# Expert steps in units of two f, with two slots each

## The edit

Two values of f form a unit. `activate` writes both into the two halves of one PSUM bank, one gelu and one gated product of 512 elements per partition take both, and `mix` does both. Gelu results and gated ones have two slots of a unit each. The semaphores count units. VectorE does the product of a unit at its even f, TensorE mixes a unit at its even f and activates the unit after the next at its odd f. In pieces 13 and 14 of the gate stage a unit each is activated, so four f instead of two.

```diff
--- before.py
+++ after.py
@@ -48,6 +48,8 @@
 SUB = 16
 SUBS = GT // SUB
 SIDE = 2
+UNIT = 2
+UNITS = LOW // UNIT
 ROWS = GTILES * QH
 HITS = 2 * TOPK
 LOOKUPS = ROWS * TOPK // HITS
@@ -140,9 +142,10 @@
         iota_p = sb("iota_p", [CODES, NP, SIDE], F16)
         iota_f = sb("iota_f", [CODES, LOW, SIDE], F16)
         iota_c = sb("iota_c", [P, CAND, HITS], F16)
-        chunks = sb("chunks", [P, 5, GT])
-        act_h, gated = chunks[:, 0:2, :], chunks[:, 2:5, :]
-        silu = act_h
+        chunks = sb("chunks", [P, 4 * UNIT, GT])
+        act_h = chunks[:, 0:2 * UNIT, :].rearrange("p (s k) t -> p s k t", s=2)
+        gated = chunks[:, 2 * UNIT:4 * UNIT, :].rearrange("p (s k) t -> p s k t", s=2)
+        silu = chunks[:, 0:GTILES, :]
         fqT = chunks[:, 0:QH // 2, :]
         sc = sb("sc", [P, GTILES, QH, 2, KEYS])
         v_sc = sc[:, 0, :, :, :].rearrange("p h s k -> p (h s) k")
@@ -448,23 +451,24 @@
                     act.wait_ge(delta_psum, g * GTILES + j)
                 nc.scalar.copy(vT[:, :, :], pair[j][:, :].rearrange("p (k t) -> p k t", k=PAIRS)).then_inc(vT_taken, 1)
 
-            def gelu(g, f):
-                act.wait_ge(h_psum, g * LOW + f + 1)
-                if f >= 2:
-                    act.wait_ge(gated_ready, g * LOW + f - 1)
-                nc.scalar.activation(act_h[:, f % 2, :], pair[2][:, (f % 2) * 512:(f % 2) * 512 + GT], ACT.Gelu
-                                     ).then_inc(gelu_done, 1)
+            def gelu(g, s):
+                act.wait_ge(h_psum, g * UNITS + s + 1)
+                if s >= 2:
+                    act.wait_ge(gated_ready, g * UNITS + s - 1)
+                nc.scalar.activation(act_h[:, s % 2, :, :], pair[2][:, s % 2 * 512:s % 2 * 512 + UNIT * GT]
+                                     .rearrange("p (k t) -> p k t", t=GT), ACT.Gelu).then_inc(gelu_done, 1)
 
             def activate(g, follows):
                 for f in range(2, LOW):
-                    gelu(g, f)
+                    if f % UNIT == 0 and f + UNIT < LOW:
+                        gelu(g, f // UNIT + 1)
                     if f - 2 in TURN_AT:
                         take_values(g, TURN_AT.index(f - 2))
                     if follows and f == EXP_AT:
                         exponentiate(g + 1)
 
             def gate_products(g):
-                act.wait_ge(mixed, g * LOW + LOW)
+                act.wait_ge(mixed, g * UNITS + UNITS)
                 for j in range(GTILES):
                     nc.scalar.activation(silu[:, j, :], pair[3][:, j * 512:j * 512 + E], ACT.Silu).then_inc(silu_done, 1)
 
@@ -792,11 +796,13 @@
 
                     if f == 0:
                         dve.wait_ge(gates_taken, g * SUBS + SUBS)
-                    dve.wait_ge(gelu_done, g * LOW + f + 1)
-                    if f >= 3:
-                        dve.wait_ge(mixed, g * LOW + f - 2)
-                    nc.vector.tensor_tensor(gated[:, f % 3, :], act_h[:, f % 2, :], gates[:, f, :], ALU.mult
-                                            ).then_inc(gated_ready, 1)
+                    if f % UNIT == 0:
+                        s = f // UNIT
+                        dve.wait_ge(gelu_done, g * UNITS + s + 1)
+                        if s >= 2:
+                            dve.wait_ge(mixed, g * UNITS + s - 1)
+                        nc.vector.tensor_tensor(gated[:, s % 2, :, :], act_h[:, s % 2, :, :], gates[:, f:f + UNIT, :], ALU.mult
+                                                ).then_inc(gated_ready, 1)
                     if f in SCALE_AT:
                         scale_values(g, SCALE_AT.index(f))
                     if f == NORM_AT:
@@ -952,26 +958,29 @@
                                                 hot_w[0:CODES, u % 2, half, t // SIDE, :, t % SIDE], start=(half == 0), stop=(half == 1))
                 last.then_inc(gates_psum, 1)
 
-            def activate(g, f):
-
-                if f >= 2:
-                    pe.wait_ge(gelu_done, g * LOW + f - 1)
+            def activate(g, s):
+
+                if s >= 2:
+                    pe.wait_ge(gelu_done, g * UNITS + s - 1)
                 else:
-                    pe.wait_ge(gelu_done, g * LOW)
-                for c in range(NC):
-                    last = nc.tensor.matmul(pair[2][:, (f % 2) * 512:(f % 2) * 512 + GT], wdT[:, c, f, :],
-                                            xnT[:, c, bass.ds(g * GT, GT)], start=(c == 0), stop=(c == NC - 1))
+                    pe.wait_ge(gelu_done, g * UNITS)
+                for f in range(s * UNIT, s * UNIT + UNIT):
+                    at = s % 2 * 512 + f % UNIT * GT
+                    for c in range(NC):
+                        last = nc.tensor.matmul(pair[2][:, at:at + GT], wdT[:, c, f, :],
+                                                xnT[:, c, bass.ds(g * GT, GT)], start=(c == 0), stop=(c == NC - 1))
                 last.then_inc(h_psum, 1)
 
-            def mix(g, f, follows):
-                pe.wait_ge(gated_ready, g * LOW + f + 1)
-                if f == 0:
+            def mix(g, s, follows):
+                pe.wait_ge(gated_ready, g * UNITS + s + 1)
+                if s == 0:
                     pe.wait_ge(y_ready, g * GTILES)
                     if follows:
                         pe.wait_ge(sc_taken, (g + 2) * GTILES)
-                for j in range(GTILES):
-                    last = nc.tensor.matmul(pair[3][:, j * 512:j * 512 + E], gated[:, f % 3, j * P:(j + 1) * P],
-                                            wup_sb[:, f, :], start=(f == 0), stop=(f == LOW - 1))
+                for f in range(s * UNIT, s * UNIT + UNIT):
+                    for j in range(GTILES):
+                        last = nc.tensor.matmul(pair[3][:, j * 512:j * 512 + E], gated[:, s % 2, f % UNIT, j * P:(j + 1) * P],
+                                                wup_sb[:, f, :], start=(f == 0), stop=(f == LOW - 1))
                 last.then_inc(mixed, 1)
 
             def values(g, j, part, follows=True):
@@ -1012,9 +1021,10 @@
             def experts(g, follows):
 
                 for f in range(LOW):
-                    mix(g, f, follows)
-                    if f + 2 < LOW:
-                        activate(g, f + 2)
+                    if f % UNIT == 0:
+                        mix(g, f // UNIT, follows)
+                    elif f // UNIT + 2 < UNITS:
+                        activate(g, f // UNIT + 2)
                     for j in range(GTILES):
                         if f == TURN_AT[j]:
                             turn_values(g, j)
```

## The program it belongs to

```python
xn = layernorm(x)                      # 4 x 1024 tokens of 256
s = attention(xn)                      # mean of 16 heads, added to xn
q = (xn @ Wq + bq).reshape(B, S, 8, 64)
s1, s2 = q1 @ K1.T, q2 @ K2.T          # 64 keys each
v1, i1 = top_k(s1, 10); v2, i2 = top_k(s2, 10)
vals, best = top_k(v1[..., :, None] + v2[..., None, :], 10)
expert_idx = take(i1 * 64 + i2, best)  # of 4096 experts that can be reached
h = einsum('bsd,bshkd->bshk', xn, W_down[expert_idx])
h = gelu(h) * softmax(vals)
g = silu(einsum('bshk,bshkd->bsd', h, W_up[expert_idx]))
out = x + s * g
```

## Baseline

| | |
|---|---|
| median of 3 runs | 3051.7 us (3051.11 to 3054.59) |
| profiled execution, its own time | 3051.04 us |
| its span | 3049.1 us |
| TensorE busy | 2466.5 us, 81% |
| VectorE busy | 2513.7 us, 82% |
| ScalarE busy | 1425.5 us, 47% |
| mean granted TensorE clock | 0.916 |
| chain that ended last | DVE 42%, PE 40%, issue 11%, ACT 3% |

### One profiled run, no edit

One profiled execution on the slowest core, in us unless ns is written; L12 is line 12 of the kernel. 1 busy time (PEld: TensorE's weight loads), 2 busy tenths in 40 slices (PEclk: granted clock), 3 DMA queues, 4 the chain that ended last, 5 costly groups with the idle time before them and its releaser, 6 DMA issues.

```text
span 3049.1 us, 55902 instructions
## 1 busy us (share of the span) xinstructions
PE 2466.5 (81%) x16608; PEld 1694.5 (56%) x16608; DVE 2513.7 (82%) x11190; ACT 1425.5 (47%) x2615; POOL 243.2 (8%) x254
## 2 busy tenths in 40 slices
PE   5988988989987178878788778887887878878879
PEld 3443444444443156666566666665656756566667
DVE  4777777777777899889898898988988889889992
ACT  3878878878888033242342323413324233242332
POOL 0000000000000101011011010110101101011010
PEclk9999999999999589989899899998998989989879
DMA  4000000000010000000000000000000000000000
GB/s 149 4 1 4 4 1 4 3 2 4 1 59 1 4 2 8 2 9 1 9 8 2 9 8 2 9 1 9 8 2 9 1 9 8 2 9 1 9 8 4
DMA packets 36428, 29.87 MB, mean 10 GB/s; under 512 B 22256, under 2 KB 35568, under 8 KB 35824
## 3 DMA queue, kind: packets, MB, share of 16 engines
q1 hardware_dynamic: 36080, 25.73, 2.8%
HBM read 21.53 MB, written 4.19 MB: 8 GB/s over the span
## 4 chain that ended last, share of the span: by engine, by line
DVE 42%; PE 40%; issue 11%; ACT 3%; DVEq 3%; DMA 1%; SPq 0%; ACTq 0%; POOL 0%; POOLq 0%
PE pair L885 11%; PE pair L866 7%; PE pair L973 7%; PE pair L962 7%; DVE hot_p L747 6%; DVE hot_w L751 5%; DVE best_at L643 3%; DVE sc L639 3%; DVE chunks L798 3%; DVE best_at L637 3%; PE pair L1007 3%; DVE hot_f L745 2%; DVE best L641 2%; DVEq L581 2%; DVE vals_at L637 1%
## 5 line engine op out<-in xcount | busy, mean ns | idle before, releaser
L973 PE MATMUL pair<-wup_sb,chunks 128*128 128x256 f32 x2048 | 557.2, 396 | 194.6 <-DVE chunks L798 114.8
L885 PE MATMUL pair<-qT,gates 128*128 128x512 f32 (+3 forms) x1536 | 613.7, 526 | 102.8 <-DVE low_now L582 101.2
L455 ACT ACTIVATE chunks<-pair 128x256 f32<-128x256 f32 x512 | 196.2, 383 | 1034.7 <-PE pair L962 1034.4
L973 PEld LDWEIGHTS pair<-wup_sb,chunks 128*128 128x128 f32 x2048 | 375.5, 193 | 355.0 <-DVE chunks L798 191.6
L962 PE MATMUL pair<-xnT,wdT 128*128 (+1 forms) x2048 | 538.3, 386 | 0.0
L885 PEld LDWEIGHTS pair<-qT,gates 128*128 128x128 f32 x1536 | 253.1, 196 | 356.0 <-issue 191.6
L582 DVE CUSTOM_DVE_ANT_0 masked<-pair,sign 128x512 f32<-128x512 f32 (+7 forms) x512 | 388.3, 758 | 67.4 <-issue 0.5
L398 ACT ACTIVATE masked<-masked,low_now 128x512 f32<-128x512 f32 (+7 forms) x512 | 395.0, 772 | 81.8 <-DVE low_now L582 69.7
L962 PEld LDWEIGHTS pair<-xnT,wdT 128*128 128x128 f32 x2048 | 394.1, 194 | 54.6
L798 DVE TENSOR_TENSOR chunks<-chunks,gates 128x256 f32<-128x256 f32 x512 | 271.2, 532 | 180.8 <-ACT chunks L455 174.4
L441 ACT ACTIVATE gates<-pair 128x512 f32<-128x512 f32 x256 | 270.8, 1058 | 263.6 <-PE pair L951 263.4
(11 more groups left out here) (115 smaller groups left out, 2748.7 us busy)
## 6 DMA issues: line engine op xcount, KB each, us to landing
gates<-in_L_attn_inputs_dram SPq DMA_DIRECT2D x4, 1024.0 KB, 9.5
wup_sb<-in_L_ffn_W_down_dram SPq DMA_DIRECT2D x1, 4096.0 KB, 18.6
wup_sb<-in_L_ffn_W_up_dram SPq DMA_DIRECT2D x1, 4096.0 KB, 12.3
x_in<-in_L_attn_inputs_dram SPq DMA_DIRECT2D x16, 256.0 KB, 3.1
out_dram<-y SPq DMA_DIRECT2D x16, 256.0 KB, 2.6
wvu_sb<-in_L_attn_WV_up_dram SPq DMA_DIRECT2D x1, 1024.0 KB, 18.9
wvd_sb<-in_L_attn_WV_down_dram SPq DMA_DIRECT2D x2, 512.0 KB, 18.8
wqk<-in_L_attn_WQ_dram SPq DMA_DIRECT2D x16, 64.0 KB, 2.1
```

Source lines behind the costliest of these rows:

```text
L885: last = nc.tensor.matmul(pair[k][:, c + at:c + at + m], kz[:, odd, h, i * P:(i + 1) * P], qT[:, odd, i * P + at:i * P + at + m], start=Tr ...
L973: last = nc.tensor.matmul(pair[3][:, j * 512:j * 512 + E], gated[:, f % 3, j * P:(j + 1) * P], wup_sb[:, f, :], start=(f == 0), stop=(f == ...
```

## A guess before measuring

VectorE (97% busy picking keys), then TensorE (27.68 of 27.70 us) were taken as limits; 1.7 us from (a) and (b) plus 1.0 from (c), 2.7 us for each of 15 groups, about 40 us, gave 3012 us, range 2985 to 3042.

## Measured

Faster: a run takes 3.1% less time than it did.

The changed kernel takes 2956.4 us (median of 4 runs, 2955.65 to 2960.49) beside 3051.8 us before: a ratio of 0.969, 95% interval 0.9676 to 0.9704, or 95 us.

A forecast was written before the change was run, and what follows sets the result against it.

The forecast's parts named there:

- (a): Loop start: four f activated before the gap let VectorE run one selection step further, about 2.8 us; first h about 1 us later.
- (b): Gate stage: two extra activations, 0.86 us each, cost 1.7 us by the later start, all charged at TensorE's restart.
- (c): VectorE's chain: one product of 512 with one wait replaces two of 256, about 0.14 us for each of 7 pairs, 1.0 us.
- (d): From f = 16 on, TensorE has both f of a unit without waiting for VectorE; its own 27.7 us stay, no separate gain.

## Looking back

### Why the prediction was wrong

**The main cause.** The change gained 95 us (3051.8 to 2956.4), and 42 to 59 of them don't come from anything that it was made for. TensorE's program became 16 instructions longer ahead of the expert loop, and with the loop's first instruction in another place a wait behind every branch back went away. Before, each of the 13 branches back was followed by two waits, some 3.8 us in the branch and 3.1 us more between the loop's first and second instruction; after, 0.1 us is left of the second. With the old kernel's loop moved by 8 instructions, through four idle transposes and nothing else, it took 3008.6 us (ratio 0.9864, 0.9848 to 0.9881), 42 us less. Moved by 256, it took 3050.4, as if nothing had been done. The changed kernel with its loop moved back to the old place took 3015.2, 59 us more than without the move. The parts don't simply add: the place is worth 42 us to the old kernel, the units are worth 35 in the old place, and the 18 us left over are nearly all what the second wait costs the kernel in units (59) beyond what it costs the old one (42).

**The failed step: a gap taken as given.** The prediction read TensorE's 5.71 us idle time at the loop's start as one fixed number that the change could only hide in part. It was the sum of two waits, and the second depends on where the loop begins. The profile before had both in it, as 3.1 us between the loop's first and second sequencer instruction, in every one of 13 passages. The difference between groups was also there to be read: the prediction gave every group about 117 us, but in the trace before, a group behind a branch back took 125.0 us, and only one without took 117.3 (118.2 for the last that overlaps a selection), so the branch cost about 7 us each time. After the change they take 118.1 and 116.5 (117.4): without the branch the change is worth only 0.8 us per group.

**What the prediction had right, and by luck.** It put the mechanism of the change itself at 2.7 us for each of 15 groups, about 40 us. In the old place of the loop the change is worth 35 us (3050.5 to 3015.2), 2.1 us per group. Had the placement stayed, the time would have been within the range. (Times within a group of 256 tokens are counted from the transposes with which TensorE takes over the group's codes, the result of its selection; f is one of the 32 steps of the expert stage, and a unit is two of them.) But that nearness is luck: up to the product of f = 4, from there to f = 18, and from f = 18 to the next codes, the sum had 1.7, 1.0 and nothing, and the runs show 0.5, 0.3 and 1.3 us per group.

- (a) The lead of four f, and (b) its price: the prediction gave 2.8 us of gain for one more selection step inside the idle time, less 1.1 for the later first h. It named 1.7 us more for the extra activations in the gate stage and said that it charged them, but its sum never takes them off; with them (a) and (b) come to nothing. The price is real: the last gate pieces stand 3.47 us apart where they stood 2.61, and in groups that no branch precedes, four f ahead cost 1.7 to 2.4 us against two ahead (115.8 and 116.5 us, in two kernels that do the same there, against 114.1; in the last such group 117.4 in both against 115.7). In the old place, for which the sum was made, the product of f = 4 comes 0.5 us earlier (58.3 to 57.8 us behind the codes), not 1.7. Only behind a branch with its one wait of 2.5 us does the lead net 1.2 us (119.4 to 118.1).
- (c) The wide product: forecast 1.0 us per group, from seven pairs up to f = 18. From the product of f = 4 to that of f = 18 it takes 39.05 us where it took 39.32: 0.3 us. A product of 512 did cost 0.60 us, as forecast, and two of 256 cost 0.66; why one hand-over in place of two saved so little isn't shown.
- (d) The 27.7 us stretch in which TensorE is the limit was to stay as it is: it did not. With units, TensorE has activated two f more by the time that it becomes the limit, in time in which it waits for VectorE anyway: from the product of f = 18 to the next group's codes it has some 120 matmuls to do, where it had 128. That takes 27.35 us before and 26.03 after, and 26.01 in the old place. This is the largest gain of the units there, 1.3 us per group, and the prediction had it at zero.

**What units are worth by themselves.** With two f ahead of the branch and only the first wait in both, the old kernel takes 3008.6 us and the one in units 2971.3: 37 us, 2.2 us per group, of which 1.3 come behind f = 18.

**Why the second wait costs the kernel in units more.** It costs the changed kernel 4.8 us per group, and the old one 3.45. Some 0.5 of the 4.8 lie in the branch itself, which took 4.0 us in the mean in the changed kernel moved back and 3.6 in the changed one. The clock has the other part: TensorE stands still longer and then runs longer at the lower of its two levels. In the 20 us from 40 us behind the codes on, mean of 12 groups, the granted clock is 0.83 before and 0.91 with the loop moved by 8, and 0.83 in the changed kernel moved back and 0.95 in the changed one. Behind the long gap the mix of two f took 3.8 us in the mean of these groups, behind the short one 2.7, and that delays the first h made after it.

**What stays open.** That the second wait goes with the place of the loop's start is shown. Why it arises at just that place is an inference: that TensorE's code comes in blocks of 256 instructions, that in the old place a block ends right behind the loop's first instruction, and that both blocks have to be fetched again behind the branch. It fits the shifts by 8, by 16, by 256 and back by 240, and the instruction queue: 157 packets of 16 KB before, 144 with the loop moved by 8 and in the changed kernel, which is one less for each of the 13 branches back, and 158 with the loop moved by 256. This agrees with the Trainium skill, "Advanced Engine Details and Errata", section "ISA Cache", which names 16 KB lines of 256 instructions. The inference doesn't fit in full: with the changed kernel moved back there were 151 packets, one more in only six of the 13 passages, and the second wait in all 13. Other places within a block were not tried. How much the wide product alone is worth wasn't isolated either: a kernel with wide gelus and narrow products took 3026.4 us, but through waits of its own (ScalarE 117 us for products in 1400 us of the trace).

### What to carry to other kernels

Before a gap at a loop's start is taken as the price of the loop, look at the sequencer's own instructions there: if microseconds pass between the first and the second of them, as the 3.1 us did here, try some idle instructions ahead of the loop, which removed that wait here. When a change alters the number of instructions ahead of a loop, compare it with the kernel before with as many added by idle ones, or part of the result can be placement: here 42 to 59 of 95 us. And for two engines that are the limit in turn, work that the second can do ahead while it waits for the first shortens the stretch where it is the limit, even if no work goes away: here from 27.35 to 26.03 us.

### What the runs showed of the hardware

- A branch back on TensorE took 0.215 us in the attention loop (some 710 instructions per pass) and 3.3 to 4.8 us in the expert loop (some 1,800) over all the kernels run. Rows of the kernel before, attention loop and expert loop:

```profile
L901 PEldq COMPARE_BRANCH  x7: 83/215/217, 172.3 to 871.6; - x7
```

```profile
L1047 PEldq COMPARE_BRANCH  x14: 83/3750/4142, 1230.1 to 2855.9; - x14
```

  The Trainium skill, "Advanced Engine Details and Errata", section "Control Flow Timing", gives about 108 ns for a compare-and-branch; here 83 ns is what one took that did not branch back, and the taken ones cost two to some forty times the page's figure, so the measurement decides.
- With the expert loop's start in one place, some 3.1 us (2.9 to 3.6) came on top of the branch, between the loop's first and second instruction and in each of the 13 passages; with it 8 or 16 instructions further on, 0.1 to 0.2 us. To a kernel of 3050 us that was 42 us, or 1.4%, removed by 8 instructions that compute nothing.
- The instruction queue moved 16 KB packets, 9 or 10 of them for each group behind a branch back, where a pass of the loop has some 1,800 instructions: code was fetched again in every pass.
